# Behind layer 0's attention loop: other order of transposes, copies and gate products, padded up tiles, seven filler matmuls

**Profile.** The page is one execution under the profiler, slowest core; times in us unless marked ns, Lnnn a source line. Parts: engine busy times, 40 slices in busy tenths (PEclk is TensorE's granted clock), DMA queues, the critical chain, the costliest instruction groups (busy, mean ns, idle before and its releaser), DMA issues.

```text
span 157.7 us, 4039 instructions; the slowest of 8 cores (151.8 to 157.7 us)
## 1 busy us (share of the span) xinstructions
PE 136.7 (87%) x1172; PEld 75.8 (48%) x1172; DVE 94.0 (60%) x257; ACT 78.7 (50%) x149; POOL 62.7 (40%) x191
## 2 busy tenths in 40 slices
PE   5779989887888988888898799989987898769993
PEld 2246544432333333534445366674444576329882
DVE  0492957856698999895644253063979852242611
ACT  4413326389889888676850400306367964510400
POOL 7282679864472322235008881044078220021100
PEclk9968999999999999999999955699999999999999
DMA  5787201001011011111760003400000000000000
GB/s 96 202 207 251 79 27 36 17 19 25 21 25 31 19 25 23 25 25 21 223 195 30 28 21 105 194 2 0 4 2 0 4 0 4 0 2 4 0 2 19
DMA packets 7429, 7.93 MB, mean 50 GB/s; under 512 B 5364, under 2 KB 6154, under 8 KB 7118
## 3 DMA queue, kind: packets, MB, share of 16 engines
q1 hardware_dynamic: 7408, 7.68, 17.4%
HBM read 6.55 MB, written 0.07 MB: 42 GB/s over the span
## 4 chain that ended last, share of the span: by engine, by line
PE 49%; issue 12%; DVE 11%; DMA 8%; POOL 7%; ACT 6%; SPq 4%; DVEq 0%; POOLq 0%; ACTq 0%
DMA b_row<-in_b 5%; PE ps L884 4%; ACT arena L535 4%; PE ps L999 4%; PE ps L1346 3%; PE ps L1042 3%; PE ps L1020 3%; PE ps L1103 3%; PE ps L1311 3%; SPq L295 3%; DMA X<-in_x 3%; PE ps L1256 3%; PE ps L909 2%; PE ps L1094 2%; DVE nmx L742 2%
## 5 line engine op out<-in xcount | busy, mean ns | idle before, releaser
L742 DVE TENSOR_REDUCE nmx<-ps 128x2 f32<-128x1024 f32 x32 | 38.4, 1220 | 6.8 <-PE ps L999 6.6
L535 ACT ACTIVATE arena<-ps 128x512 f32<-128x512 f32 x64 | 34.8, 596 | 8.7 <-PE ps L1020 6.9
L884 PE MATMUL ps<-warm 128*128 128x512 bf16 x74 | 23.9, 432 | 2.1 <-DVE warm L677 1.6
L1042 PE MATMUL ps<-arena,vS 128*32 128x256 f32 x256 | 16.9, 384 | 1.1 <-DVE o_tok L710 0.6
L1020 PE MATMUL ps<-qmT,kqT 64*128 64x256 bf16 x128 | 12.6, 271 | 3.8 <-ACT arena L535 3.8
L314 POOL TENSOR_TENSOR rstd<-ve,minus_half 128x2 f32<-128x2 f32 (+1 forms) x7 | 4.9, 696 | 24.6 <-DVE ve L625 24.6
L365 POOL CAST qk<-nmx 128x2 bf16<-128x2 f32 x32 | 6.1, 192 | 21.2 <-DVE nmx L742 20.8
L999 PE MATMUL ps<-kqT 64*128 64x512 bf16 x64 | 12.6, 385 | 0.7 <-DVE kqT L702 0.5
L884 PEld LDWEIGHTS ps<-warm 128*128 128x128 bf16 x74 | 7.4, 110 | 11.9 <-issue 9.0
L476 ACT ACTIVATE hT<-ps,ab_b,ab_a 128x256 f32<-128x256 f32 (+1 forms) x6 | 3.3, 545 | 15.7 <-PE ps L891 11.1
L550 ACT ACTIVATE arena<-ps 128x512 f32<-128x512 f32 x4 | 2.3, 596 | 16.6 <-PE ps L1103 8.6
(11 more groups left out here) (175 smaller groups left out, 243.9 us busy)
## 6 DMA issues: line engine op xcount, KB each, us to landing
w<-in_w_e SPq DMA_DIRECT2D x1, 1296.0 KB, 8.3
w_m<-in_w SPq DMA_DIRECT2D x1, 1152.0 KB, 5.8
w_m<-in_ada_cols SPq DMA_DIRECT2D x1, 870.0 KB, 9.8
qmT<-qk SPq DMA_TRANSPOSE x32, 2.2
wq_m<-in_wqkv SPq DMA_DIRECT2D x2, 216.0 KB, 8.3
w_tail<-in_w_tails SPq DMA_DIRECT2D x2, 153.3 KB
arena<-in_ada_cols SPq DMA_DIRECT2D x1, 290.0 KB, 5.4
X<-in_x SPq DMA_DIRECT2D x1, 288.0 KB, 4.4
```

The lines of the kernel that those rows point to most:

```text
L535: act.activation(prob0[:, g % NPROB, 2 * (n % 2) + hh, 2 * cp:2 * cp + 2, :].rearrange("p c q -> p (c q)"), ps[:, EX_BANK + v % NEX, :], A ...
L742: v.tensor_reduce(nmx[:, k, :], ps[:, b:b + 2, :], AX.X, ALU.max, negate=True).then_inc(a0["m_max"], 1)
L884: mm(ps[:, bank, :], warm[:, 0:P], warm[:, :], start=True, stop=True)
L1042: last = mm(ps[RG * h:RG * (h + 1), PV_BANK[g], 0:SU], vS[:, hg, c, h, :], prob0[:, g % NPROB, h, c, :], start=(c == 0), stop=(c == T - 1) ...
```

**Timings so far.**

- device time, median of 2 runs: 159.43 us (159.33 to 159.52)
- profiled execution, its own time: 159.28 us
- its span on core 3, the slowest: 157.7 us (other cores 151.8 to 157.2)
- TensorE busy: 136.7 us (87%)
- VectorE busy: 94.0 us (60%)
- ScalarE busy: 78.7 us (50%)
- GpSimd busy: 62.7 us (40%)

**Reference program.**

```python
mod = silu(c) @ ada_w + ada_b
sh_msa, sc_msa, g_msa, sh_mlp, sc_mlp, g_mlp = split(mod, 6)
h = modulate(layer_norm(x, ln1_w, ln1_b), sh_msa, sc_msa)
x = x + g_msa * attention(h, wq, wk, wv, wo, wo_b)      # 16 heads of 9
h = modulate(layer_norm(x, ln2_w, ln2_b), sh_mlp, sc_mlp)
h = gelu(h @ fc1_w + fc1_b) @ fc2_w + fc2_b             # 144 -> 576 -> 144
x = x + g_mlp * h
# layer 1: the same attention with its own norm, then 4 experts of 576, the best 2 per token
```

**Modification.** Five things. GpSimd does three gate products ahead of `rstd_of(1, 1)` and not six, five after it, and the last three behind the norm statistics of layer 1. The fc1 weights are padded with zeros from 576 to 640 columns, so that the fifth up tile is as wide as the others. Head group 7 is brought back to tokens in bank 3, so that it doesn't wait for group 6 to be read out of bank 7. On TensorE the second half of group 7's outputs stands ahead of group 6's transposes, four of five main up tiles of half 0 now stand behind the projection and not between its steps, and seven fillers are added. VectorE copies group 7 ahead of dividing group 6, and divides group 7 ahead of the heads' copy.

```diff
@@ constants
+HIDP = NM0 * P
-W_QKV, W_FC1, W_GATE = (0, 3 * D), 6 * D, 6 * D + HID
+W_QKV, W_FC1, W_GATE = (0, 3 * D), 6 * D, 6 * D + HIDP
-TOK_BANK = 7
+TOK_BANK = (7,) * (NHG * U - 1) + (3,)
@@ gpsimd
             pool.wait_ge(ln[1]["zr"], TU)
-            for i in range(GATED0, GATED0 + 6):
+            for i in range(GATED0, GATED0 + 3):
                 gate_products(i)
-            pool.wait_ge(ln[1]["zr"], TU)
             rstd_of(1, 1)
             tails_normalised(1, 1)
             pool.wait_ge(ln[1]["zr"], T)
-            for i in range(GATED0 + 6, GATED):
+            for i in range(GATED0 + 3, GATED - 3):
                 gate_products(i)
             rstd_of(2, 0)
             tails_normalised(2, 0)
             rstd_of(2, 1)
             tails_normalised(2, 1)
+            pool.wait_ge(ln[2]["zr"], T)
+            for i in range(GATED - 3, GATED):
+                gate_products(i)
@@ vector
             outputs_copied(6)
+            outputs_copied(7)
             outputs0(6)
-            outputs_copied(7)
+            outputs0(7)
             heads_out(1, 3)
-            outputs0(7)
             last_heads_out(1, 4)
@@ tensor
             def outputs_to_tokens0(g):
                 pe.wait_ge(a0["os_ev"], g + 1)
-                if g == NGRP - 1:
-                    pe.wait_ge(a0["on"], 2 * g)
                 for j in range(TU):
-                    last = pe.transpose(ps[:, TOK_BANK, SU + j * P:SU + (j + 1) * P], oS[:, g % 2, j * P:(j + 1) * P], idf[:, :])
+                    last = pe.transpose(ps[:, TOK_BANK[g], SU + j * P:SU + (j + 1) * P], oS[:, g % 2, j * P:(j + 1) * P], idf[:, :])
@@ up_tails
-                    r = P if m < NM0 - 1 else R0
                     g = RG * (m // 2)
-                    last = mm(ps[0:r, UP_BANK[u][m // 2], SU * (m % 2):SU * (m % 2 + 1)], w_tail[g:g + KT_, W_FC1 + m * P:W_FC1 + m * P + r],
+                    last = mm(ps[:, UP_BANK[u][m // 2], SU * (m % 2):SU * (m % 2 + 1)], w_tail[g:g + KT_, W_FC1 + m * P:W_FC1 + (m + 1) * P],
                               hR[g:g + KT_, u, :], start=(u == 1 and m % 2 == 0), stop=(u == 0), tile_position=(g, 0), skip_group_check=True)
@@ up_main
-                    r = P if m < NM0 - 1 else R0
-                    last = mm(ps[0:r, UP_BANK[u][m // 2], SU * (m % 2):SU * (m % 2 + 1)], w1_m[:, m * P:m * P + r], hT[:, u, :],
+                    last = mm(ps[:, UP_BANK[u][m // 2], SU * (m % 2):SU * (m % 2 + 1)], w1_m[:, m * P:(m + 1) * P], hT[:, u, :],
@@ tensor, behind the loop
             head_outputs0(6, 2)
             head_outputs0(7, 0)
+            head_outputs0(7, 2)
             outputs_to_tokens0(6)
-            head_outputs0(7, 2)
-
-            transpose_first_heads0(1)
             pe.wait_ge(ln[1]["r"], 1)
             pe.wait_ge(s["w1_in"], 16)
             up_main(0, range(1))
             outputs_to_tokens0(7)
+            keep_warm(4, 1)
+            transpose_first_heads0(1)
+            keep_warm(4, 1)
+            transpose_last_heads0(1)
             project_first_heads0(1)
-            transpose_last_heads0(1)
-            up_main(0, range(1, 2))
             project_last_heads0(1)
-            up_main(0, range(2, NM0))
+            up_main(0, range(1, NM0))
             pe.wait_ge(s["wf_in"], 48)
             up_tails(0, (0, 2, 4, 1, 3))
+            keep_warm(4, 3)
             transpose_main(1, 1)
             transpose_tails(1, 1)
+            keep_warm(4, 2)
             pe.wait_ge(s["gated"], GATED0)
             pe.wait_ge(s["ones_h"], 1)
             down(0)
```

More of the change, by code:

```diff
@@ L136, in two_blocks @@
         w_tail = sb("w_tail", [P, NWT])
-        w1_m = sb("w1_m", [P, HID + E * HID])
-        ada_c1 = w1_m[:, HID:HID + 3 * NMOD * (D + 1)].rearrange("p (n f) -> p n f", n=3 * NMOD)
+        w1_m = sb("w1_m", [P, HIDP + E * HID])
+        ada_c1 = w1_m[:, HIDP:HIDP + 3 * NMOD * (D + 1)].rearrange("p (n f) -> p n f", n=3 * NMOD)
         w2_0 = sb("w2_0", [P, NM0, D])
@@ L282, in _ @@
             tails_in(W_FC1, W_GATE, 3, "wf_in")
-            sp.dma_start(w1_m[:, 0:HID], w1[:, 0:HID]).then_inc(s["w1_in"], 16)
+            sp.dma_start(w1_m[:, 0:HIDP], w1[:, 0:HIDP]).then_inc(s["w1_in"], 16)
             tails_in(W_QKV[1], W_FC1, TU, "wt1_in")
@@ L302, in _ @@
             sp.wait_ge(s["cols_v"], 4 * NMOD)
-            sp.dma_start(w1_m[:, HID:], w1[:, HID:]).then_inc(s["we_in"], 16)
+            sp.dma_start(w1_m[:, HIDP:], w1[:, HIDP:]).then_inc(s["we_in"], 16)
             sp.wait_ge(s["acc_v"], 2 * E)
@@ L706, in outputs0 @@
                 v.wait_ge(a0["ot"], g + 1)
-                src = ps[:, TOK_BANK, SU:2 * SU].rearrange("p (t h c) -> p t h c", h=G4, c=RG)
+                src = ps[:, TOK_BANK[g], SU:2 * SU].rearrange("p (t h c) -> p t h c", h=G4, c=RG)
                 v.reciprocal(rc[:, g % 2], src[:, :, :, 0]).then_inc(a0["on"], 1)
@@ L1310, in up_tile @@
                 if main:
-                    mm(to, w1_m[:, HID + m * P:HID + (m + 1) * P], hT[:, 0, 0:P], start=(m % 4 == 0), stop=False, skip_group_check=True)
+                    mm(to, w1_m[:, HIDP + m * P:HIDP + (m + 1) * P], hT[:, 0, 0:P], start=(m % 4 == 0), stop=False, skip_group_check=True)
                 else:
@@ L1382, in _lay_out @@
     wqkv = [np.concatenate([f[L0 + n] for n in ("wq", "wk", "wv")], axis=1), f[L1 + "w_qkv"]]
-    w1 = np.concatenate([f[L0 + "fc1_w"], f[L1 + "w1"].transpose(1, 0, 2).reshape(D, E * HID)], axis=1)
-    tails = [(wqkv[0], np.zeros(3 * D, np.float32)), (wqkv[1], f[L1 + "b_qkv"]), (w1[:, 0:HID], f[L0 + "fc1_b"]),
-             (f[L1 + "w_gate"], np.zeros(E, np.float32)), (w1[:, HID:], f[L1 + "b1"].reshape(-1))]
+    pad = np.zeros(HIDP - HID, np.float32)
+    fc1 = np.concatenate([f[L0 + "fc1_w"], np.zeros((D, HIDP - HID), np.float32)], axis=1)
+    w1 = np.concatenate([fc1, f[L1 + "w1"].transpose(1, 0, 2).reshape(D, E * HID)], axis=1)
+    tails = [(wqkv[0], np.zeros(3 * D, np.float32)), (wqkv[1], f[L1 + "b_qkv"]), (fc1, np.concatenate([f[L0 + "fc1_b"], pad])),
+             (f[L1 + "w_gate"], np.zeros(E, np.float32)), (w1[:, HIDP:], f[L1 + "b1"].reshape(-1))]
     wo = [f[L0 + "wo"], f[L1 + "w_proj"]]
```

**Effect.** The edit saved 4.8% of the run time.

The changed kernel takes 151.68 us (median of 11 runs) against 159.14 us for the kernel before (10 runs): ratio 0.952, 95% interval 0.9481 to 0.9559. It is 4.8% faster.

What follows compares the result with a forecast made beforehand. The prediction took the serial chain to half 1's transposes and TensorE's clock to set the end on the slowest core: 159.4 - 1.3 (chain and tails) - 2.3 (clock) = 155.8 us, range 152.8 to 159.3.

Steps and rivals of the forecast that it cites:

- the larger term: TensorE's half clock, about 91.3 to 101.6 us, costs up to 5 us; somewhat over half a chance of gain, 2.3 us summed.
- fillers in the gaps: Added TensorE work in the pauses may keep the clock up or let it return sooner; somewhat over half a chance.
- the chain and the tails together: Serial chain from last head groups to half 1's transposes, plus tails: 1 to 1.5 us saved, net of fillers.
- The five tails: Up tails took 1.90 us; three side by side save about 0.5 us for each half, twice that at half clock.
- The residual: VectorE's step after the projection: separate bank and earlier transposes bring it forward by about 1 to 1.5 us.
- The fillers: Five fillers on TensorE's way to the transposes cost some 1.2 us.
- The gate split: Three gate products fewer ahead of the deviation: its 0.86 us between ready and begun should mostly go.
- The three gate products moved behind layer 1's norm statistics: Deferred products fall where GpSimd idles and cost nothing.
- The other side: Clock falls all the same, sooner; fillers, wider tile and up tiles run at half speed: about 160.5 us; slower by over 2%: 0.06.

**Why the prediction was wrong.**

**The direction was right and the larger term was rightly the clock; its size was not.** Forecast were 155.8 us with a range from 152.8; measured were 151.7. The main cause of the gain is that TensorE no longer falls to 1.2 GHz behind the loop: 119 of 208 recorded core spans had a long fall before (a mean clock of 0.98 or less), 1 of 96 after.

**The clock: this step failed.** The prediction priced TensorE's fall at up to 5 us, gave its going somewhat over half a chance on the core that ends last, and put 2.3 us into the sum ("about 2 us of weight" in its words; somewhat over half of 5 would be above 2.5). Measured it is about 6 us. In the kernel before, the slowest core's span is typically 157.6 us (159.14 less the 1.56 us by which the time exceeds that span), while cores that kept their clock took 150.5: 7.1 us between them. After, it is 150.1 against 149.1: 1.0 us. The difference, 6.1 us, is the clock (with what is left of the spread between cores); the other 1.4 us is the path at full clock; together 7.5 us, the measured gain.

Two things made the term too small. The price: the slowest of eight is the core that fell longest. In 16 of 26 recorded executions of the kernel before it had a mean clock of 0.956 or 0.957, which over its span is some 13.6 us at half speed and not 10. On the traced slowest core 10.2 us of that lie behind the loop and 3.4 us near its start, at 9.4 us. Two of the eight traced cores of the changed kernel without fillers have this early fall too, so it isn't what the change removes. And the weight: in these two kernels the fall on the slowest core is either there or gone. No recorded execution of either kernel lies between 153.2 and 156.8 us, and the forecast of 155.8 us stands in that gap. With the 5.9 us between the two cores of the profile counted in full, the prediction's own sum would have given 159.4 - 1.3 - 5.9 = 152.2 us.

**Fillers can hold the clock, but here they weren't needed.** The prediction named fillers in the gaps. Put into the kernel before by themselves, they brought the long falls from 119 in 208 core spans to 1 in 32 and the time to 155.4 us. But the changed kernel without any filler took 151.72 us, no slower, with no long fall in 32. So long falls can be kept away in two ways: by fillers, or by the new order and bank together with fewer gate products ahead of the deviation (the gate split) and the fifth tile of 128 columns (the wide tile). Of this second way no part is enough: long falls were 32 in 64 with the wide tile alone (157.6 us), 9 in 32 with the gate split alone (157.7), 9 in 40 with wide tile and gate split in the old order (155.5), 8 in 40 with order, bank and gate split and the old tile of 64 columns (156.9). Order, bank and gate split with fillers and the old tile had 1 in 32 (153.5).

**The path: right in its sum, wrong in its parts.** For the chain and the tails together 1 to 1.5 us were forecast, and 1.4 us measured (kept cores, 150.5 to 149.1). The five tails were to save 0.5 us in each half through the wider fifth tile and saved 0.77 (1.90 to 1.13), so the wide tile is nearly all of it: with it alone kept cores already take 149.3 us. The residual was to come 1 to 1.5 us earlier through the separate bank and the earlier transposes and came 0.6; order, bank and gate split without the wide tile leave kept cores at 150.5 us, as before. The fillers were priced at 1.2 us. With the wide tile they cost nothing measurable (151.68 us with, 151.72 without); with the tile of 64 columns, cores that kept their clock took 150.9 us with fillers and 150.5 without, about 0.4 us. That the sum came out right is thus in part luck: a chain gain put too high stood against fillers put too dear.

**The gate split: right, and it matters more for the clock than for the path.** Three gate products fewer ahead of the deviation were to take away most of the 0.86 us between its input and its start; it fell to 0.14 us. With the old placing of the products put back into the changed kernel, the time was 154.2 us, 2.6 us more. Cores at full clock lost only 0.5 of it (149.6 against 149.1); the slowest core of each of the four executions was one with a short fall. The three gate products moved behind layer 1's norm statistics cost nothing, as said: on core 4 they run from 99.48 to 102.24 us, and the chain of waits doesn't pass through them.

**The other side did not come.** The feared case was a clock that falls all the same, and sooner, at about 160.5 us. None of the eight traced cores fell behind the loop, and of 96 core spans one had a long fall (158.65 us).

What stays open is why a given core falls. The gate split, which only takes a pause away, brought the long falls from 119 in 208 to 9 in 32; fillers, which only add work, brought them to 1 in 32. Both act, but no run gives a measure common to them. Nor does any run take apart the order of the transposes, the order of VectorE's copies and the separate bank, or give them alone; their joint part is inferred from wide tile and gate split without them (9 long falls in 40) against both with them and no fillers (0 in 32).

**What to carry to other kernels.**

Where a trace has two levels of the clock, split the core spans of many executions into those that kept it and those that did not: the first group shows what a change is worth on the path, and the share of the second shows the rest. Where the slowest of eight cores is measured, one core in five is enough to spoil the time: with 8 long falls in 40 core spans one kernel here took 156.9 us, though its cores at full clock took 150.5. Price such a term whole and for the core that fell longest, with a chance for each outcome, and don't average it into the sum. Check in a trace where a core's falls lie before you count them for a change. Look for queue entries of another engine that stand ahead of the last serial step (here gate products ahead of a norm's deviation), and give tiles that should run side by side the same width, by zeros if need be. When a change has several parts that could each do the job, take each out and put each in alone: here taking the fillers out showed nothing, putting them in alone showed 3.7 us.

**What the runs showed of the hardware.**

The clock can fall without a long idle time. On core 7 of the kernel before it fell at about 87.5 us and was at 0.50 for 10.2 us. The last pause of TensorE that the timeline shows ahead of the fall is 0.30 us long and ends at 82.4 us:

```profile
82.42 0.72 PE L1083 MATMUL ps<-wo_t,oTt 37*128 37x144 f32 x4 [0.30 <-DVE oTt L727]
...
86.82 0.67 PE L897 MATMUL ps<-cst,z 128*128 128x128 f32 x2
87.53 2.26 PE L1114 MATMUL ps<-w,arena 128*128 128x144 f32 x8
```

The windows of that core (columns as in the others: TensorE's busy time first, the clock third from the end):

```profile
87.00:90.00 3.00, 2.86 (x12) 2.56 (x11) 0.54 (x1) 1.49 (x4) 2.42 (x4) 0.58 0.07 28
90.00:93.00 3.00, 3.00 (x12) 1.29 (x10) 2.29 (x13) 0.00 (x0) 1.58 (x2) 0.50 0.01 3
93.00:96.00 3.00, 3.00 (x10) 2.01 (x7) 0.16 (x1) 0.28 (x1) 0.00 (x0) 0.50 0.70 221
```

TensorE is recorded as busy for 8.86 of these 9 us, and stays at half clock. The Trainium skill, page "TensorE: Matmul & The Clock Gate", section "A second HAM failure mode: psum-queue depth-cycling", describes a kernel in which TensorE is idle briefly between groups of matmuls and its clock goes back and forth. The trace agrees in that the pauses around the falls are short: the longest one that the timelines of the kernel before show in that stretch is 1.25 us, on core 4. It differs in that each core fell and came back there once only, and that core 7 fell with TensorE busy for 4.97 of the 5.08 us ahead of the fall.

The return can take long though TensorE is busy. After falling behind the loop, the traced cores of the kernel before stayed at half clock for 3.4, 10.2 or 13.7 us. On cores 1 and 2, with 3.4 us, the clock was back at 90.8 and 90.9 us, as the second tails began; on core 7 it stayed down through those tails and most of the up tiles behind them, to 97.7 us. What decides between the two is not shown.

Zeros can pay. The fifth tile at 128 columns in place of 64 does more work and took the tails of a half from 1.90 to 1.13 us, its main up products from 2.57 to 2.42 us, and the kept cores from 150.5 to 149.3 us.

The same work can fall or hold. Two cores of one execution did the same work up to 87.8 us with the same pauses, and one stayed at full clock while the other was at half for 10.2 us.
